# The order in which four engines take the steps of one head group: key products before the first inverse product

## The edit

No instruction is added or removed. The lists of the common iterations are reordered on all three engines, and those of b = 0 and b = NG - 3 = 13 in a few places.

```diff
@@ -834,12 +834,12 @@
 
 
 
-            ORDER = ("SO P4 Z0 SQ Z1 K0 K1 OUT0 Z2 P5 Z3 K2 OUT1 OUT2 P6 P7 LA1 K3 LA2 OUT3 OUT4 LB1 OUT5 LB2 P0 OUT6 "
-                     "U1_0 U1_1 N21_0 N21_1 P1 U2_0 P2 P3 U2_1 VT0 OUT7 O0 VT1 O1 O2 O3 VT2 VT3").split()
-            ORDER_A = ("SQ SO P4 E0 Z0 E1 Z1 P5 E2 Z2 W SK S4 LA1 E3 P6 LA2 Z3 S5 LB1 P7 S6 LB2 U1_0 P0 U1_1 S7 P1 S0 P2 "
-                       "U2_0 U2_1 S1 P3 O0 VT0 O1 VT1 S2 O2 O3 VT2 S3 VT3").split()
-            ORDER_V = ("SO D0 D1 SQ P4 K0 D2 OUT0 K1 P5 OUT1 K2 D3 OUT2 K3 P6 OUT3 OUT4 OUT5 P7 OUT6 N21_0 P0 N21_1 P1 "
-                       "P2 OUT7 P3 O0 O1 O2 O3").split()
+            ORDER = ("P4 Z0 SO SQ Z1 K0 K1 OUT0 Z2 Z3 P5 K2 OUT1 K3 P6 P7 LA1 OUT2 LA2 OUT3 OUT4 LB1 OUT5 OUT6 LB2 P0 "
+                     "U1_0 U1_1 N21_0 N21_1 P1 U2_0 P2 P3 U2_1 VT0 VT1 OUT7 O0 VT2 O1 VT3 O2 O3").split()
+            ORDER_A = ("SQ P4 SO SK E0 Z0 E1 Z1 E2 Z2 Z3 W E3 P5 S4 P6 LA1 LA2 S5 P7 LB1 S6 LB2 U1_0 P0 U1_1 S7 P1 S0 U2_0 "
+                       "P2 S1 U2_1 P3 VT0 VT1 O0 S2 VT2 O1 VT3 S3 O2 O3").split()
+            ORDER_V = ("D0 D1 SO SQ P4 K0 D2 OUT0 K1 D3 K2 K3 OUT1 P5 OUT2 P6 OUT3 OUT4 P7 OUT5 OUT6 N21_0 P0 N21_1 P1 P2 "
+                       "OUT7 P3 O0 O1 O2 O3").split()
             RING_A, RING_V = ("LA1", "LA2", "LB1", "LB2", "U1", "U2", "VT"), ("SQ", "N21", "O", "SO", "OUT", "DN")
 
             def kind(item):
@@ -862,13 +862,13 @@
                 ),
                 0: (
                     ("SQ K0 Z0 K1 Z1 LA1 K2 Z2 LA2 K3 Z3 LB1 P4 LB2 P5 U1_0 U1_1 P6 N21_0 N21_1 P7 U2_0 U2_1 P0 O0 P1 O1 "
-                     "VT0 P2 VT1 P3 O2 O3 VT2 VT3").split(),
-                    ("SQ Z0 Z1 LA1 Z2 LA2 Z3 LB1 W P4 LB2 P5 S4 U1_0 U1_1 SK P6 S5 U2_0 U2_1 P7 S6 P0 S7 O0 P1 S0 O1 VT0 "
-                     "P2 S1 VT1 P3 S2 O2 O3 VT2 S3 VT3").split(),
+                     "P2 VT0 P3 VT1 O2 VT2 VT3 O3").split(),
+                    ("SQ Z0 Z1 LA1 Z2 LA2 Z3 LB1 W P4 LB2 P5 S4 U1_0 U1_1 SK P6 S5 U2_0 U2_1 P7 S6 P0 S7 O0 P1 S0 O1 "
+                     "P2 S1 VT0 P3 S2 VT1 O2 VT2 S3 VT3 O3").split(),
                     ("SQ K0 K1 K2 K3 P4 MIX3 P5 N21_0 N21_1 P6 P7 P0 O0 P1 O1 P2 P3 O2 O3").split(),
                 ),
                 NG - 3: (
-                    ("SO Z0 P4 Z1 SQ Z2 K0 OUT0 K1 OUT1 Z3 K2 P5 K3 P6 OUT2 P7 LA1 OUT3 LA2 OUT4 LB1 OUT5 LB2 P0 OUT6 "
+                    ("Z0 SO P4 Z1 SQ Z2 K0 OUT0 K1 OUT1 Z3 K2 P5 K3 P6 OUT2 P7 LA1 OUT3 LA2 OUT4 LB1 OUT5 LB2 P0 OUT6 "
                      "U1_0 U1_1 N21_0 P1 N21_1 U2_0 P2 U2_1 P3 VT0 OUT7 VT1 O0 O1 O2 O3 VT2 VT3").split(),
                     ("SQ Z0 E0 Z1 P4 Z2 E1 SO Z3 E2 E3 W P5 LA1 S4 LA2 P6 LB1 S5 LB2 P7 S6 U1_0 P0 U1_1 SK S7 P1 U2_0 S0 "
                      "P2 S1 U2_1 P3 VT0 VT1 S2 O0 O1 O2 O3 VT2 S3 VT3").split(),
```

## The computation

```python
mixed = hidden_states @ w_qkv                 # (4, 256, 256) @ (256, 8192)
z = (hidden_states @ w_z).reshape(B, S, 32, 128)
mixed = silu(causal_conv1d(mixed, conv_w))    # 4 taps
q, k, v = split(mixed); q = l2norm(q); k = l2norm(k)
beta = sigmoid(hidden_states @ w_b)
g = -exp(A_log) * softplus(hidden_states @ w_a + dt_bias)
def step(St, inp):                            # scan over 256 tokens, per value head
    q_t, k_t, v_t, g_t, b_t = inp
    St = St * exp(g_t)
    delta = (v_t - k_t @ St) * b_t
    St = St + outer(k_t, delta)
    return St, q_t @ St
core = rms_norm(core) * norm_weight * silu(z)
x = x + core.reshape(B, S, 4096) @ w_out + moe(xn)
```

## The kernel as it stood

| | before |
|---|---|
| median of 3 runs | 1090.73 us (1088.9 to 1095.81) |
| profiled execution, its own time | 1092.16 us |
| its span | 1090.3 us, mean granted clock 0.987 |
| PE busy | 1027.7 us (94%) |
| PEld busy | 787.6 us (72%) |
| DVE busy | 801.1 us (73%) |
| ACT busy | 635.2 us (58%) |
| POOL busy | 523.3 us (48%) |
| chain that ended last, by engine | PE 50%, DVE 16%, ACT 6%, issue 4%, POOL 2%, DMA 1% |

### One profiled run, no edit

One profiled execution on the slowest core, in us unless ns is written; L12 is line 12 of the kernel. 1 busy time (PEld: TensorE's weight loads), 2 busy tenths in 40 slices (PEclk: granted clock), 3 DMA queues, 4 the chain that ended last, 5 costly groups with the idle time before them and its releaser, 6 DMA issues.

```text
span 1090.3 us, 22259 instructions
## 1 busy us (share of the span) xinstructions
PE 1027.7 (94%) x8190; PEld 787.6 (72%) x8190; DVE 801.1 (73%) x1469; ACT 635.2 (58%) x1176; POOL 523.3 (48%) x1140
## 2 busy tenths in 40 slices
PE   4979999999999999999999999999999999998997
PEld 4865666677677777778686868686877778775876
DVE  4473332268699888888988898889798889889544
ACT  4432221235586767686767677676767576666552
POOL 4500000188282838373746555564738383846530
PEclk9989999999999999999999999999999899999899
DMA  9933110160424151524242423233332515152221
GB/s 321 389 136 109 45 44 23 65 207 2 87 87 96 68 124 41 123 60 105 68 128 44 127 43 121 44 120 47 118 69 95 116 48 124 44 122 39 39 47 49
DMA packets 183513, 103.16 MB, mean 95 GB/s; under 512 B 155632, under 2 KB 169584, under 8 KB 180080
## 3 DMA queue, kind: packets, MB, share of 16 engines
q1 hardware_dynamic: 181872, 97.55, 32.9%
q0 software_dynamic: 1536, 4.20, 1.2%
HBM read 79.77 MB, written 21.95 MB: 93 GB/s over the span
## 4 chain that ended last, share of the span: by engine, by line
PE 50%; DVE 16%; ACT 6%; issue 4%; POOL 2%; DMA 1%; SPq 0%; DVEq 0%; ACTq 0%
PE rg L1591 7%; DVE nm L1299 6%; PE rg L1558 5%; PE rg L1574 5%; DVE shared_down_or_conv L1262 5%; PE pj L1422 4%; PE pj L1424 4%; PE pj L1423 4%; PE rg L1566 3%; PE rg L1492 3%; PE rg L1575 2%; ACT vn L1234 2%; ACT sqk L1188 2%; DVE hidden_or_decays L1271 2%; PE rg L1537 2%
## 5 line engine op out<-in xcount | busy, mean ns | idle before, releaser
L1089 POOL TENSOR_TENSOR rows<-rows,shared_down_or_conv 128x126 f32<-128x126 f32 (+22 forms) x496 | 189.3, 382 | 230.3 <-DMA shared_down_or_conv<-n_scratch 192.6
L1262 DVE SCALAR_TENSOR_TENSOR shared_down_or_conv<-pj,taps,shared_down_or_conv 128x510 f32<-128x510 f32 x372 | 275.5, 744 | 26.7 <-ACT shared_down_or_conv L1140 13.9
L1092 POOL TENSOR_TENSOR rows<-rows 128x126 f32<-128x126 f32 (+22 forms) x496 | 197.1, 397 | 38.9
L1422 PE MATMUL pj<-xhi,whi 128*128 128x512 f32 x376 | 163.9, 436 | 1.0 <-DVE shared_down_or_conv L1262 1.0
L1299 DVE SCALAR_TENSOR_TENSOR nm<-rg,wneg,hidden_or_decays 128x512 f32<-128x512 f32 (+1 forms) x256 | 139.3, 609 | 18.5 <-PE rg L1494 18.1
L1424 PE MATMUL pj<-xhi,wlo 128*128 128x512 f32 x376 | 149.4, 397 | 0.0
L1423 PE MATMUL pj<-xlo,whi 128*128 128x512 f32 x376 | 149.0, 396 | 0.0
L1140 ACT ACTIVATE shared_down_or_conv<-pj,taps 128x512 f32<-128x512 f32 x124 | 85.2, 687 | 99.4 <-PE pj L1424 97.6
L1591 PE MATMUL rg<-wo,gated 128*128 128x256 f32 x512 | 131.7, 392 | 0.1
L1591 PEld LDWEIGHTS rg<-wo,gated 128*128 128x128 f32 x512 | 94.9, 193 | 15.0 <-issue 1.3
L1422 PEld LDWEIGHTS pj<-xhi,whi 128*128 128x128 f32 x376 | 71.0, 189 | 39.6 <-issue 21.8
(11 more groups left out here) (238 smaller groups left out, 1995.2 us busy)
## 6 DMA issues: line engine op xcount, KB each, us to landing
hidden_or_decays<-eg_scratch SPq DMA_DIRECT2D x16, 1536.0 KB, 8.2
wraw<-w_heads SPq DMA_DIRECT2D x16, 776.0 KB, 4.5
w1a<-w_up SPq DMA_DIRECT2D x9, 1024.0 KB, 7.6
shared_down_or_conv<-n_scratch SPq DMA_DIRECT2D x32, 256.0 KB
w2a<-w_down SPq DMA_DIRECT2D x8, 512.0 KB
wo<-w_out SPq DMA_DIRECT2D x16, 256.0 KB
n_scratch<-nm SPq DMA_DIRECT2D x64, 64.0 KB
rt_scratch<-shared_down_or_conv SPq DMA_DIRECT2D x32, 128.0 KB
```

Of the source, the lines that this page charges most:

```text
L1089: gp.tensor_tensor(tmp, rb[:, 0:r, t:t + 1].to_broadcast([P, r, w]), nb[:, t:t + 1, t + 1:].to_broadcast([P, r, w]), ALU.mult).then_inc(el ...
L1092: gp.tensor_tensor(rb[:, 0:r, t + 1:], rb[:, 0:r, t + 1:], tmp, ALU.add).then_inc(elim, 1)
L1262: v.scalar_tensor_tensor(out=y, in0=it.pbank[item][:, :, 0:S - s], scalar=taps[par][:, piece(j)[0], KS - 1 - s:KS - s], in1=y, op0=ALU.mul ...
L1422: te.matmul(bank, whi[par][w], xhi[:, k, cols], start=(k == 0), stop=False)
```

## A guess before measuring

TensorE was taken to bound the kernel; savings of 4.8 us (SQ), 3.2 us (LB2) and half of LA1's 6.9 us, together 11.5 us, less about 4 us given back, left -7.5 us: 1083 us, between 1074 and 1094.

## On the chip

The edit cost 2.8% of the run time.

The change made the kernel slower by 2.8%: 1121.95 us (median of 10, 1114.79 to 1126.79) against 1090.22 us for the kernel before (median of 10). The ratio is 1.0279, with a 95% interval of 1.0248 to 1.0309.

A forecast was written before the change was run, and what follows sets the result against it.

The forecast's parts named there:

- The step that failed: Whole kernel: with no instruction added or removed, reordering wins back only TensorE's idle time, some 21 us over twelve common iterations.
- The full granted clock: TensorE, 250 to 850 us: busy 579.3 of 600 us at the full granted clock, so it bounds the kernel.
- The way to a slower time: VectorE falls behind after late O2 and O3; TensorE waits about 0.8 us per iteration for banks, 10 us more: 1101 us.
- The gain: Whole kernel: 11.5 us saved ahead of SQ, LB2 and LA1, about 4 us given back, leaving -7.5 us.
- the waits ahead of LA1: TensorE ahead of LA1: 6.9 us idle, half put down to VectorE's `nm` passes; that half counted as saved.
- those ahead of LB2: TensorE ahead of LB2: ten waits of 0.3 us behind a single output product, 3.2 us, all counted as saved.
- the 4.8 us ahead of SQ: TensorE ahead of SQ: 4.8 us waiting for the squares, all counted as saved because P4, Z0 and SO cover them.
- The give-back of about 4 us: One output product between LA2 and LA1, later last outputs on VectorE, LB2's bank waiting for OUT3's addition: about 4 us lost.
- The 51.0 us that I gave for one iteration: Length of one iteration in the kernel before, taken as (836.7 - 275.3) / 11.
- That the elimination can begin earlier: GpSimd: K3's evacuation ends some microseconds earlier, so its elimination can begin earlier; no gain in time was stated.

## Afterwards

### Why the prediction was wrong

Predicted were 1083 us in a range of 1074 to 1094 and a chance of 0.10 for slower by over 1%; the kernel came out at 1121.95 us, 2.8% slower.

**The main cause.** The new order puts VectorE's decay scans D3 (two instructions of line L1271) at the same moment as GpSimd's 3.5 us subtraction of the next head's weights. While that one instruction runs, the scan stands still: it takes 3.95 us instead of 0.68 (the median of before) in every common iteration. With only D3 moved 3 to 4 us forward and the rest of the change kept, the kernel took 1074.45 us, 1.1% less than before; with only D3 moved onto the subtraction in the kernel before, it took 1119.56 us, 2.8% more. With the subtraction cut into six instructions and all orders as changed it took 1076.53 us, 1.2% less than before, so it is the overlap with one long instruction that costs and not D3's place in the list. By the Trainium skill, "SBUF — State Buffer", section "Who interferes with whom", VectorE and GpSimd share one pair of SBUF ports, which is an exclusive lock, and a VectorE instruction with two SBUF inputs contends with a GpSimd instruction that reads SBUF. The traces agree: the scan reads two SBUF tensors, began 0.06 us behind the subtraction and took 3.95 us beside its 3.48. The runs show the exclusion; that its seat is this port they do not show.

**How 3.3 us on VectorE, twelve times, become 47 us.** The span was 1118.9 us, and 1071.7 us with D3 moved forward. The twelve common iterations took 644.4 us after, and 598.9 us with D3 moved forward. Two parts of nearly equal size make up the 45.5 us. The first is waiting: VectorE empties the banks of the key product K2 and the output product OUT1 late, and TensorE stands ahead of LA1 and LA2 (steps of the triangular inverse), which take these banks next. The second is TensorE's clock. Two iterations of after that hardly differ in their waits (TensorE idle 2.8 and 2.7 us) show it:

```profile
808.10:859.90 51.80, 49.01 (x458) 39.05 (x458) 47.77 (x80) 33.50 (x68) 27.16 (x64) 1.00 0.35 86
588.70:643.30 54.60, 51.89 (x457) 41.31 (x457) 47.72 (x80) 33.43 (x67) 28.47 (x67) 0.94 0.32 82
```

The last columns are granted clock, DMA share and GB/s. Three of the twelve iterations kept the full clock and took 51.7 us on average. If all had, the twelve would have taken 620.5 us: 21.6 us over 598.9 are waits, and the remaining 24 us are the clock. TensorE's own idle time says the same: 33.4 us in these twelve iterations, and 12.1 us with D3 forward. Windows of one iteration after; the second begins where the clock fell:

```profile
426.40:449.50 23.10, 21.50 (x153) 14.69 (x152) 22.82 (x38) 13.63 (x24) 13.85 (x28) 1.00 0.28 43
449.50:452.90 3.40, 2.33 (x75) 1.64 (x76) 3.33 (x7) 0.19 (x1) 0.00 (x0) 0.50 0.35 50
452.90:456.40 3.50, 3.50 (x45) 2.90 (x37) 3.36 (x7) 2.67 (x5) 0.00 (x0) 0.51 0.20 31
```

TensorE's timeline of that iteration, where it stood, and the eight output products behind:

```profile
447.83 0.18 PE L1513 MATMUL rg<-hidden_or_decays,nm 32*32 32x32 f32 x1 [1.36 <-DVE nm L1299]
451.62 0.23 PE L1524 MATMUL rg<-rf,p 32*32 32x32 f32 x1 [1.07 <-DVE acc L1389]
...
453.48 3.38 PE L1591 MATMUL rg<-wo,gated 128*128 128x256 f32 x8
```

TensorE had waited 1.36 us ahead of LA1 and done LA1's small products when the clock went to its lower level of 1.2 GHz at 449.5 us, ahead of the second wait, and it stayed there for some 7 us; eight output products took 3.38 us where they took 1.99 before. The clock fell in 9 of the 12 iterations, for 3.4 to 10.2 us each time: in three of them between LA1 and LA2's wait, in the others at the end of LA2's wait or up to 2.1 us behind it. With OUT1 added ahead of K3, which took LA2's wait away and kept LA1's, it fell in 3 of 12, each time behind LA1's wait; with D3 forward, in none; in the kernel before, in 2, both behind a wait of 1.2 or 2.0 us ahead of LA1. That the waits bring the lower clock rests on this count of one profiled execution each, and they do not always bring it: three iterations had both waits and kept the full clock, and so did one of before with a wait of 1.5 us. No run made a wait of a chosen length. The Trainium skill, "TensorE: Matmul & The Clock Gate", section "Part 1: The HAM clock gate", has a block that sets the clock by how busy TensorE has been of late, with 1.2 and 2.4 GHz as its two levels. The traces agree on the levels (granted 0.50 and 1.00); on what sets them they have only the count above.

Point by point:

- **The step that failed: "Nothing is added or removed, so the order can win back only TensorE's idle time".** It took every duration as a property of its instruction. VectorE's busy time grew by 38.2 us with the same 1469 instructions; the scans alone grew by 39.2 us. A scan's duration depended on what GpSimd ran beside it, and TensorE's busy time on its clock. Nor is it quite so that nothing is removed: the program's own steps are the same, but ScalarE has 24 table loads fewer. The kernel before showed the neighbourhood: its subtraction ended at 440.82 us and its scans began at 441.88 us. The new list takes the steps P5, OUT1 and K2 out from between K1 and D3. In the iteration that began at 426 us (423 us before), counted from its squares, D3 went from 18.8 to 15.5 us and the subtraction from 14.3 to 15.4 us.
- **The full granted clock was carried over from before.** The forecast took TensorE's busy time from a stretch at the full clock and let only the idle time change. Between 250 and 850 us the granted clock was 1.00 before and 0.95 after; the mean of the whole run fell from 0.987 to 0.960.
- **The way to a slower time was half right.** It named VectorE falling behind and TensorE waiting for banks, 10 us in all. But it laid this on the output steps O2 and O3, now last in the list, and these are in the kernel that took 1074.45 us. The delay came from the scan, the waits were worth 21.6 us, and the clock about doubled that.
- **The gain was forecast rightly in sign, and its size is near in part by luck.** I expected -7.5 us; with D3 moved forward the rest of the change gives -12.75 us (1087.2 to 1074.45). TensorE's idle time between 250 and 850 us falls from 20.7 to 15.1 us (600 less 584.87 busy), near the forecast, but its terms came out otherwise: both what was saved and what was given back were larger. The iterations at the lower clock also go from 2 to none, which I had not counted.
- **The terms of the sum.** In that same kernel, between 250 and 850 us, the waits ahead of LA1 are gone altogether (6.9 us, where half was counted), those ahead of LB2 too (3.2 us), and of the 4.8 us ahead of SQ (the sums of squares) 2.2 are left, where all was counted. The give-back of about 4 us was expected ahead of LA2 and LB2; it came as 9.4 us ahead of an output product, by the order of the banks OUT1, which follows K1 in its bank. Small waits within LA2's products, 3.0 us before, fell to 0.3, which was not counted. The 51.0 us that I gave for one iteration also contain the first group's 46.5 us; the twelve common ones took 51.6 us each before.
- **LA1's wait was read wrongly.** I took half of it as a wait for VectorE's `nm` passes, whose bank LA1 inherits. In the old list LA1 stands five places behind OUT0, whose bank had been free for 7 to 9 us when LA1 began. What came last was the transfer that brings back the blocks which GpSimd eliminates (L1015, `p<-rt_scratch`): in all seven waits that the window counts, it landed 0.09 us ahead of LA1. In one of them VectorE had ended K2's passes at 543.6 us, and the transfer, issued at 541.4 us, took 3.3 us:

```profile
L1015 SPq DMA_DIRECT2D p<-rt_scratch x1: 782/782/782, 541.4 to 541.4; - x1
544.76 0.18 PE L1513 MATMUL rg<-hidden_or_decays,nm 32*32 32x32 f32 x1 [1.54 <-issue]
```

  With D3 forward the same transfer landed 3.4 to 5.8 us ahead of LA1 in the twelve iterations. That the elimination can begin earlier was in the prediction, but without a price.

### What to carry to other kernels

When steps are reordered on one engine, lay the new times beside the long instructions of an engine that can hold it up, here VectorE's two-input scans beside GpSimd's elementwise work: a 0.7 us step can grow by the whole of a 3.5 us one, and the profile books it as busy. A mean that rises in a line whose shapes and count stayed the same is the sign of it. Where the meeting can't be avoided, cut the long instruction: six pieces brought back 45 of the 47 us here, at 1.5 us more of GpSimd's time per iteration.

### What the runs showed of the hardware that was not expected

- **Not every VectorE instruction stands still beside GpSimd.** With D3 forward, the subtraction ran from 436.72 to 440.18 us beside the `nm` passes of K1, K2 and K3, which read one operand from PSUM and the other from SBUF:

```profile
435.85 5.60 DVE L1299 SCALAR_TENSOR_TENSOR nm<-rg,wneg,hidden_or_decays 128x512 f32<-128x512 f32 x10
```

  Ten passes in 5.60 us is the pace of the undisturbed ones (the four of K0 in 2.18). So these passes can stand beside the subtraction at no cost, and the scans can't.
- **The hold goes both ways.** With the subtraction cut into six, the second and third piece, beside the scans, took 1.10 us and the others 0.73, and the two scans took 1.21 and 1.15 us instead of 0.68: the two engines take turns, one instruction at a time.
- **Two square roots side by side save table loads.** ScalarE has 24 instructions fewer after, two per common iteration, all of them table loads of 1283 ns (L1199 and L1151 have 4 each instead of 16), since the square roots of SO and SK now follow each other and share one load. ScalarE's busy time fell by 30.4 us, and with D3 forward it is 603.3 us. No run took this part alone, so its share of the 12.75 us is open.
- **A short delay can cost more in clock than in waiting.** An iteration took 49.9 us with D3 forward, 51.7 with the two waits around LA1 (0.7 to 1.5 us each) at the full clock, and 54.4 on average when the clock fell as well: 1.8 us for the waits and 2.7 for the clock.
